# A fused adaLN, ternary FFN, long-convolution and FP8 kernel: both parts of u in one moving operand, the step decay on GpSimd, transposes between the down products

## The chip, the cores and the metric

One Trainium2 chip (trn2), all 8 cores. Each core runs the same program on its own eighth of the work: 16 of the 64 batch entries and 16 of the 32 channels. The metric is the device time of the slowest core, in microseconds.

## What is computed

The reference works on x of shape 64 x 32 x 512 (batch, channel, time), in two layers.

```python
x = x + ffn0(einsum('bct,bcd->bdt', x, W[cond]))          # layer 0
#   ffn0(v) = (silu(v @ gate.T) * (v @ up.T)) @ down.T     ternary weights with scales, 512 -> 1792 -> 512
x = x + ffn1(cond1(x))                                     # layer 1
#   cond1(u): K[h, l] = 2 Re sum_n Ct[h, n] exp(dtA[h, n] * l)      (64 states, 512 lags)
#             y = causal convolution of u with K along time, + u * D, masked by a length per batch entry
#   ffn1(v):  a = fp8(v / s_in) * s_in, b = fp8(w / s_w) * s_w, out = a @ b.T, then fp8(out / s_out) * s_out
```

## The kernel before

A core holds 256 rows (16 batch entries x 16 channels) of 512 times, as two row tiles of 128. It is written by hand, one block of instructions for each engine, with semaphores between them; so each engine runs its list in the written order, and a wait holds up all that stands behind it on the same engine.

**Stage 1, the hidden loop (about 11 to 57 us).** The inputs are mixed (`mix`), and then 14 blocks `j` of 128 hidden units go by. For each, PE makes 16 gate and up products (`up_proj`, L918, each 128x256, activations split in a high and a low part), then the two products of the block two steps back for row tile 0 (`down_proj(0, j - 2)`, L932, 128x512). ACT applies silu (`hidden(j)`, L446) and rounds to the high part (L450); DVE multiplies by the up half (L571, called `hidden(j)` on DVE too; this document writes h5 for that of j = 5); GpSimd subtracts for the low part (`hidden_low`, L354). The weights come by 14 loads of 768 KB that GpSimd issues, the later six each behind a `hidden_low` (`LOAD_AT`). Between these, the engines make the convolution kernel from the state-space parameters, by the tables `side_work` and `work_before`: on DVE rates, angles, the exponential of the step decay (`ssm_step_decay`, j = 0 and 1), phases, output gain, scale, factors (j = 5), and after PE's `conv_kernel` (L950, j = 7) the kernel's two float16 parts (`kernel_parts`, L759 and L760, with a permuted output), which SP writes to DRAM and loads again as Toeplitz tiles (`toep`). GpSimd makes `c_over_a` (L381 to L393) ahead of its first `hidden_low`, and the tables of decay powers (L364, L369) behind its second and third. ACT issues four loads in `residual_loads` (L481 to L483) behind its part of j = 5. At j = 8 to 11 DVE rounds a quarter of the FP8 weights each (`w1_rounded`). After the loop PE runs the products that are left: four blocks for row tile 1 (`DOWN_BETWEEN`), the last two for row tile 0, and then ten blocks for row tile 1 (22 products at a stretch).

**Stage 2, the turn and the convolution (57 to 74 us).** For row tile tt, DVE scales the accumulator and adds the residual x (`residual_sums`, L836 and L838, in halves), ACT sums the magnitudes of x1 (`magnitudes`, L509), DVE forms a power of two for each row (L844 to L847) and scales the rows into `z` (L849). PE transposes them (`turn`, L965) and spreads the powers (L971); ACT writes the first float16 part of u (`first_part`, L513) and DVE the second (`second_parts`, L854). `convolve(tt)` (L985) makes 96 products: for each of 8 channels and 4 diagonal blocks `d`, kernel part 0 by u part 0, part 0 by part 1, and part 1 by part 0. The moving operand has 64, 48, 32 or 16 columns. GpSimd multiplies the mask and gain by the row powers (L435, 128x512) into `unscale_m`.

**Stage 3, the FP8 product (70 us to the end).** DVE takes a half of the convolution out of PSUM, times `unscale_m` (`conv_values`, L804), and splits it: `clip_small` (L797), `coarse` (L794), `fine_small` (L800); ACT makes the fourth piece (`coarse_small`, L529). `last_product(tt)` (L999) makes 2 x 12 products. ACT scales the result (L533), DVE and ACT split it once more, PE joins the parts through an identity (`join_outputs`, L1009), and DVE adds x1 (`rows_out`, L809). Row tile 0 goes out by ACT's queue, row tile 1 by SP's in two halves.

## Time and profile before

| | us |
|---|---|
| median of 3 runs (lowest, highest) | 88.19 (87.3, 88.42) |
| time of the profiled execution | 86.5 |
| span of its slowest core (core 3), first to last instruction | 84.6 |
| spans of the eight cores | 83.2 to 84.6 |
| PE, DVE, ACT, POOL busy on core 3 | 72.1, 62.4, 27.1, 29.2 |
| time of the profiled execution that lies outside the span of core 3 | 1.9 |

Times in the views are microseconds from the span's start on that core. A row of a timeline has start, duration (of several instructions from the first start to the last end), engine, line, operation, output<-input with shapes, count, and in brackets how long the engine was idle before it and who ended that. An instruction can start while the one ahead of it on the same engine still writes, so starts lie closer than durations.

### The profile page before, as it was taken

Reading aid. Unit: us, or ns where it says so; the run is one execution under the profiler, and the core shown is the slowest. Engines: PE = TensorE matmul, PEld = TensorE weight load, DVE = VectorE, ACT = ScalarE, POOL = GpSimd, SP = SyncE. Lnnn points to the kernel's source line nnn. Section 1 sums busy time; section 2 is a strip of 40 time slices with the busy share of each in tenths; the row PEclk is TensorE's granted clock in tenths of the full one; section 3 lists DMA queues with packets and bytes.
Section 4 is the critical chain, followed back from the end, with each engine's and each line's share of the span. In section 5 each row is a group of like instructions: output and inputs, shape, how many; then the busy total and the mean of one; then the engine's idle time right before and its main releaser. Section 6 shows DMA issues by size and latency. Waiting matters only on the chain.

```text
span 84.6 us, 1949 instructions; the slowest of 8 cores (83.2 to 84.6 us)
## 1 busy us (share of the span) xinstructions
PE 72.1 (85%) x727; PEld 64.2 (76%) x727; DVE 62.4 (74%) x196; ACT 27.1 (32%) x72; POOL 29.2 (35%) x59
## 2 busy tenths in 40 slices
PE   5999989459999992999969999659999979999830
PEld 5998978359899991999849798437778978988610
DVE  0598874898999999279999999557506779965670
ACT  0700054312304630493751321312203422547500
POOL 5399110657499434061430404391003206000000
PEclk9999999999999999999999999995699999999999
DMA  0699999999999999999999469999972000000015
GB/s 10 98 246 308 330 306 359 310 369 306 337 343 354 340 336 315 355 315 309 314 279 337 165 183 352 199 314 279 341 246 97 4 0 8 0 0 8 0 58 190
DMA packets 5770, 19.08 MB, mean 225 GB/s; under 512 B 1144, under 2 KB 1664, under 8 KB 5632
## 3 DMA queue, kind: packets, MB, share of 16 engines
q0 software_dynamic: 2160, 11.01, 40.6%
q1 hardware_dynamic: 2320, 6.12, 25.4%
q10 hardware_dynamic: 1280, 1.82, 7.9%
q8 instruction: 6, 0.10, 0.4%
q14 instruction: 4, 0.03, 0.1%
HBM read 18.38 MB, written 0.57 MB: 224 GB/s over the span
## 4 chain that ended last, share of the span: by engine, by line
DVE 31%; PE 28%; DMA 18%; issue 9%; ACT 5%; ACTq 4%; POOL 2%; DVEq 1%
DMA ffn_weights<-weights 15%; PE acc L932 9%; DVE x_in L571 6%; DVE w_exp L779 4%; PE ps_gate L985 4%; PE ps_gate L918 4%; PE ps_up L918 3%; DVE w_raw L780 3%; PE ps_misc L999 3%; PE acc L999 3%; DMA cond_in<-cond_w 3%; DVE w_exp L778 2%; DVE u L854 2%; ACT x_in L446 2%; DVE w_raw L777 2%
## 5 line engine op out<-in xcount | busy, mean ns | idle before, releaser
L932 PE MATMUL acc<-ffn_weights 128*128 128x512 f32 x56 | 17.2, 434 | 1.7 <-POOL ffn_weights L354 0.8
L354 POOL TENSOR_TENSOR ffn_weights<-x_in,ffn_weights 128x256 fp32r<-128x256 f32 x13 | 10.3, 790 | 21.6 <-ACT ffn_weights L450 21.6
L932 PEld LDWEIGHTS acc<-ffn_weights 128*128 128x128 f32 x56 | 10.6, 208 | 4.3 <-ACT ffn_weights L450 1.2
L450 ACT ACTIVATE ffn_weights<-x_in 128x256 fp32r<-128x256 f32 x14 | 5.9, 420 | 22.9 <-DVE x_in L571 22.7
L918 PE MATMUL ps_gate<-y_hi,ffn_weights 128*128 128x256 f32 x56 | 9.6, 294 | 3.5 <-DMA ffn_weights<-weights 3.2
L918 PEld LDWEIGHTS ps_gate<-y_hi,ffn_weights 128*128 128x128 f32 x56 | 7.9, 188 | 6.1 <-DMA ffn_weights<-weights 5.4
L571 DVE SCALAR_TENSOR_TENSOR x_in<-ps_up,param,x_in 128x256 f32<-128x256 f32 x14 | 6.7, 478 | 4.5 <-ACT x_in L446 4.4
L918 PE MATMUL ps_up<-y_hi,ffn_weights 128*128 128x256 f32 x56 | 8.9, 281 | 0.0
L918 PE MATMUL ps_gate<-y_lo,ffn_weights 128*128 128x256 f32 x56 | 8.9, 280 | 0.0
L918 PE MATMUL ps_up<-y_lo,ffn_weights 128*128 128x256 f32 x56 | 8.8, 280 | 0.0
L446 ACT ACTIVATE x_in<-ps_gate,param 128x256 f32<-128x256 f32 x14 | 6.4, 460 | 4.7 <-issue 3.2
L957 PE MATMUL ps_gate<-ones 128*128 128x128 bf16 x73 | 6.8, 281 | 1.0 <-POOL ones L406 1.0
L918 PEld LDWEIGHTS ps_up<-y_lo,ffn_weights 128*128 128x128 f32 x56 | 7.6, 188 | 0.0
L918 PEld LDWEIGHTS ps_gate<-y_lo,ffn_weights 128*128 128x128 f32 x56 | 7.6, 188 | 0.0
L918 PEld LDWEIGHTS ps_up<-y_hi,ffn_weights 128*128 128x128 f32 x56 | 7.6, 188 | 0.0
L957 PEld LDWEIGHTS ps_gate<-ones 128*128 128x128 bf16 x73 | 6.6, 133 | 1.0 <-POOL ones L406 1.0
L350 POOL DMA_DIRECT2D ffn_weights<-weights x13 | 7.2, 574 | 0.0
L435 POOL TENSOR_TENSOR w_exp<-w_raw,x_in 128x512 f32<-128x512 f32 x2 | 2.6, 1286 | 11.4 <-ACT x_in L517 11.4
L797 DVE TENSOR_SCALAR w_exp<-x_in 128x256 f32<-128x256 f32 x8 | 3.0, 373 | 2.4 <-ACT x_in L533 2.4
L985 PEld LDWEIGHTS ps_gate<-u,toep 128*128 128x128 f16 x96 | 3.3, 118 | 0.3 <-DVE u L854 0.3
L985 PEld LDWEIGHTS ps_up<-u,toep 128*128 128x128 f16 x96 | 3.3, 118 | 0.3 <-DVE u L854 0.3
L854 DVE TENSOR_TENSOR u<-ps_misc,u 128x256 f16<-128x256 f32 x3 | 1.2, 418 | 3.2 <-ACT u L513 3.2
(172 smaller groups left out, 125.7 us busy)
## 6 DMA issues: line engine op xcount, KB each, us to landing
ffn_weights<-weights POOLq DMA_DIRECT2D x13, 768.0 KB, 17.2
toep<-conv_kernel_padded SPq DMA_DIRECT2D x8, 512.0 KB, 8.6
w_raw<-w SPq DMA_DIRECT2D x1, 1024.0 KB, 11.1
x_in<-x_mix SPq DMA_DIRECT2D x2, 256.0 KB, 5.5
x_in<-x_mix ACTq DMA_DIRECT2D x2, 256.0 KB, 7.0
ffn_weights<-weights POOLq DMA_DIRECT2D x1, 512.0 KB, 7.8
x_residual<-x_mix ACTq DMA_DIRECT2D x2, 256.0 KB
ffn_weights<-weights POOLq DMA_DIRECT2D x1, 256.0 KB, 10.3
```

Of the source, the lines that this page charges most:

```text
L350: pool.dma_start(w_all[:, j, :, :], weights[j, :, :, :]).then_inc(s_w[j], 16)
L354: nc.gpsimd.tensor_tensor(h_lo[:, j, :], act_h[:, j % HBUFS, :], h_hi[:, j, :].bitcast(F32), ALU.subtract).then_inc(s_hlo, 1)
L446: A(act_h[:, j % HBUFS, :], pg[j % 2][:, 0:ROWS], ACT.Silu, scale=gate_sc[:, j:j + 1]).then_inc(s_silu, 1)
L450: A(h_hi[:, j, :], act_h[:, j % HBUFS, :], ACT.Copy).then_inc(s_hhi, 1)
L571: V.scalar_tensor_tensor(act_h[:, j % HBUFS, :], pu[j % 2][:, 0:ROWS], up_sc[:, j:j + 1], act_h[:, j % HBUFS, :], ALU.mult, ALU.mult).then ...
L779: step(V.tensor_scalar(e, e, FP8_MIN_NORMAL, ROUND_E4M3, ALU.max, ALU.mult))
L797: return V.tensor_scalar(dst, zv, SMALL, -SMALL, ALU.min, ALU.max)
L918: last = M(ps[:, 0:ROWS], w[:, j, k, :], (y_hi, y_lo)[part][:, k, :], start=(part == 0 and k == 0), stop=(part == 1 and k == KT - 1))
L932: last = M(acc[tt][:, :], h[:, j, tile_cols(tt)], down_w[:, j, :], start=(j == 0 and part == 0), stop=(j == NJ - 1 and part == 1))
L957: M(ps[:, 0:P], ones[:, :], ones[:, :], start=True, stop=True)
L985: last = M(ps[:, hn, d:KT, :], toep[:, kp, hs, T - (d + 1) * P:T - d * P, hn], u[:, part, h, 0:KT - d, :], start=(d == 0 and (kp, part) == ...
L999: last = M(last_banks[tt][n][:, 0:T // 2], q[:, c, tile_cols(tt)], w1_q[:, c, half_cols(n)], start=(i == 0 and c == 0), stop=(i == len(par ...
```

## The change

1. The step decay's exponential moves from DVE (`ssm_step_decay_start`, `ssm_step_decay`) to GpSimd (`step_decay`), between `a_squared` and `c_by_a`, thus ahead of the first `hidden_low`. Each of its operations waits for the one before. DVE's side work is dealt out again, the decay tables come one step earlier (`DECAY_AT`), `channel_bound` on PE and `ssm_trig` on ACT move by a step, and `residual_loads` goes from j = 5 to j = 6.
2. ACT writes the kernel with channels last, so that `kernel_parts` reads and writes without a permutation. The shift in the exponent's integer is replaced by a product with 2^23 in the instruction before.
3. The row's power of two is taken from the magnitudes of the scaled product plus those of the residual (`residual_magnitudes`), not from those of their sum. The products go to `z`, the sums to `x1`.
4. `DOWN_BETWEEN` is 5, and `turn(0)` stands after down product block 9 of row tile 1, with blocks 10 to 13 behind it. The 12 warm-up products before `convolve(0)` are gone.
5. The convolution has 64 products for a row tile: kernel part 0 by both parts of u as one moving operand (128, 96, 64 or 32 columns), into two halves of the bank, and kernel part 1 by u part 0. ACT copies the second half of the bank to `low` (`conv_low`), and DVE adds it to the first before it multiplies.
6. Row tile 0 is joined between the two halves of `last_product(1)`; the output of row tile 0 goes by SP, the last half by ACT.

```diff
-        DECAY_AT = {1: (0, 3), 2: (3, 5)}
+        DECAY_AT = {0: (0, 3), 1: (3, 5)}
-        DOWN_BETWEEN = 4
+        DOWN_BETWEEN, TURN_AT = 5, 10
...
+            def step_decay():
+                v, kk, r, p, t = rate[:, :, :], s_k[:, :, :], s_r[:, :, :], s_p[:, :, :], s_t[:, :, :]
+                power = s_int[:, :, :]
+                pool.wait_ge(s_rate, 2)
+                after(TS(v, v, -87.0, 88.0, ALU.max, ALU.min))
...
+                for n in range(6, 0, -1):
+                    after(TS(p, p, 1.0 / math.factorial(n), None, ALU.add))
+                    after(TT(p, p, r, ALU.mult))
+                after(TS(t, p, 1.0, None, ALU.add))
+                TT(e_pow[:, 0, :, :], t, power.bitcast(F32), ALU.mult).then_inc(s_e1, 1)
...
+            a_squared()
+            step_decay()
             c_by_a()
...
-            side_work = {0: (ssm_half_angle,), 4: (ssm_trig,), 5: (residual_loads,), 7: (lambda: w1_scaled(0, 1),),
+            side_work = {0: (ssm_half_angle,), 3: (ssm_trig,), 6: (residual_loads,), 7: (lambda: w1_scaled(0, 1),),
...
+            def conv_low(tt, n):
+                act.wait_ge(s_conv, 2 * tt + n + 1)
+                act.wait_ge(s_wq, KT)
+                A(halves(low, tt)[n], by_rows(conv_banks[2 * tt + n][:, HS * KT * B:]), ACT.Copy).then_inc(s_low, 1)
...
             def conv_values(tt, n):
                 dve.wait_ge(s_conv, 2 * tt + n + 1)
-                return mark(V.tensor_tensor(halves(z, tt)[n], by_rows(conv_banks[2 * tt + n][:, 0:HS * KT * B]),
-                                            halves(unscale_m, tt)[n], ALU.mult))
+                dve.wait_ge(s_low, 2 * tt + n + 1)
+                high = by_rows(conv_banks[2 * tt + n][:, 0:HS * KT * B])
+                step(V.tensor_tensor(halves(z, tt)[n], high, halves(low, tt)[n], ALU.add))
+                return mark(V.tensor_tensor(halves(z, tt)[n], halves(z, tt)[n], halves(unscale_m, tt)[n], ALU.mult))
...
-            side_work = {0: (ssm_angles, scale_factors, ssm_step_decay_start), 1: (ssm_step_decay, ssm_output_gain),
-                         2: (ssm_phases,), 3: (ssm_reduce,), 4: (ssm_scale, channel_gain), 5: (ssm_factors,), 6: (static_mask,),
-                         7: (kernel_skip, kernel_parts)}
+            side_work = {0: (ssm_angles, scale_factors), 1: (ssm_phases,), 2: (ssm_reduce,), 3: (ssm_output_gain,),
+                         4: (ssm_scale, channel_gain), 5: (ssm_factors,), 6: (static_mask,), 7: (kernel_skip, kernel_parts)}
...
                 for n in range(2):
-                    step(V.tensor_tensor(x1[:, tt, half_cols(n)], acc[tt][:, half_cols(n)], down_row[:, half_cols(n)], ALU.mult))
-                    dve.wait_ge(s_xr[tt], 16)
-                    V.tensor_tensor(x1[:, tt, half_cols(n)], x1[:, tt, half_cols(n)], xr[:, tt, half_cols(n)], ALU.add
+                    V.tensor_tensor(z[:, tt, half_cols(n)], acc[tt][:, half_cols(n)], down_row[:, half_cols(n)], ALU.mult
+                                    ).then_inc(s_prod, 1)
+                for n in range(2):
+                    dve.wait_ge(s_prod, 2 * tt + n + 1)
+                    V.tensor_tensor(x1[:, tt, half_cols(n)], z[:, tt, half_cols(n)], xr[:, tt, half_cols(n)], ALU.add
                                     ).then_inc(s_x1, 1)
...
+                            def both_parts():
+                                return M(ps[:, :, hn, d:KT, :], toep[:, 0, hs, shifts, hn], u[:, :, h, 0:KT - d, :],
+                                         start=(d == 0), stop=(d == KT - 1))
+                            def kernel_rest():
+                                return M(ps[:, 0, hn, d:KT, :], toep[:, 1, hs, shifts, hn], u[:, 0, h, 0:KT - d, :],
+                                         start=False, stop=False)
...
-            last_product(last)
+            last_product(last, (0,))
             pe.wait_ge(s_eye, 1)
-            for tt in range(TILES):
-                for n in range(2):
-                    join_outputs(tt, n)
+            for n in range(2):
+                join_outputs(0, n)
+            last_product(last, (1,))
+            for n in range(2):
+                join_outputs(last, n)
```

PE, from the last up products of the hidden loop to the first products of the convolution, before (`acc` are the down products' banks, `ps_misc<-eye_f,x_in` the transposes, `ps_up<-ones` the warm-up):

```order
L918 MATMUL ps_up<-y_lo,ffn_weights 128x256 x4
L932 MATMUL acc<-ffn_weights 128x512 x34
L965 MATMUL ps_misc<-eye_f,x_in 128x128 x4
L971 MATMUL ps_gate<-eye_f,row_pow 128x128
L957 MATMUL ps_up<-ones 128x128 x12
L985 MATMUL ps_up<-u,toep 128x4x16 x3
L985 MATMUL ps_up<-u,toep 128x3x16 x3
```

The same place after:

```order
L977 MATMUL ps_up<-y_lo,ffn_weights 128x256 x4
L991 MATMUL acc<-ffn_weights 128x512 x26
L1024 MATMUL ps_misc<-eye_f,x_in 128x128 x4
L991 MATMUL acc<-ffn_weights 128x512 x8
L1030 MATMUL ps_gate<-eye_f,row_pow 128x128
L1046 MATMUL ps_up<-u,toep 128x8x16
L1050 MATMUL ps_up<-u,toep 128x4x16
```

Eight down products now stand between the transposes and the convolution, the warm-up is gone, and a pair of products takes the place of three.

DVE, from the scaled rows of row tile 1 to the quantized halves of row tile 1, before (`w_exp` is the memory of `unscale_m` and `low`, `x_in` that of `z`):

```order
L849 TENSOR_SCALAR x_in<-x,row_scale 128x256 x2
L804 TENSOR_TENSOR x_in<-ps_up,w_exp 128x4x64
L854 TENSOR_TENSOR u<-acc,u 128x8x32
L854 TENSOR_TENSOR u<-ps_misc,u 128x8x32
L804 TENSOR_TENSOR x_in<-ps_up,w_exp 128x4x64
L797 TENSOR_SCALAR w_exp<-x_in 128x4x64
```

The same place after:

```order
L905 TENSOR_SCALAR x_in<-x,row_scale 128x256
L858 TENSOR_TENSOR x_in<-ps_up,w_exp 128x4x64
L859 TENSOR_TENSOR x_in<-x_in,w_exp 128x4x64
L910 TENSOR_TENSOR u<-acc,u 128x8x32
L910 TENSOR_TENSOR u<-ps_misc,u 128x8x32
L858 TENSOR_TENSOR x_in<-ps_up,w_exp 128x4x64
L859 TENSOR_TENSOR x_in<-x_in,w_exp 128x4x64
L849 TENSOR_SCALAR w_exp<-x_in 128x4x64
```

Each half now takes two operations: L858 with one input in PSUM, and L859 with both inputs in SBUF.

POOL, from the end of its first loads to its first low part, after (before, the three `a_squares` rows were followed at once by `over_a`):

```order
L400 TENSOR_TENSOR a_squares<-a_squares 128x8
L419 TENSOR_SCALAR rate<-rate 128x16
L420 TENSOR_SCALAR step_multiple<-rate 128x16
...
L432 TENSOR_TENSOR exp_powers<-step_term,step_power 128x16
L433 TENSOR_TENSOR grow_t<-step_poly,step_power 128x8
L434 TENSOR_SCALAR grow<-step_power 128x8
L435 TENSOR_TENSOR grow<-grow,grow_t 128x8
L407 TENSOR_TENSOR over_a<-decay_dt,a_squares 128x8
...
L365 TENSOR_TENSOR ffn_weights<-x_in,ffn_weights 128x256
```

The 26 operations of `step_decay`, L419 to L435, are new here, in front of the first low part (L365).

## Rows read from the trace of the kernel before

**Rows 1.** Chain of waits that ended last, core 3: start, us, what

```profile
56.72 6.86 PE acc L932 x22
...
70.53 3.37 PE ps_gate L985 x96
73.90 1.32 PE acc L999 x12
```

**Rows 2.** Timeline of POOL, core 3

```profile
10.76 0.20 POOL L384 TENSOR_TENSOR a_squares<-a_squares 128x8 f32<-128x8 f32 x1
...
16.10 0.22 POOL L390 TENSOR_TENSOR c_prod<-param,over_a 128x16 f32<-128x16 f32 x1
16.40 0.20 POOL L392 TENSOR_TENSOR c_over_a<-c_prod 128x8 f32<-128x8 f32 x1
...
19.32 0.78 POOL L354 TENSOR_TENSOR ffn_weights<-x_in,ffn_weights 128x256 fp32r<-128x256 f32 x1 [1.33 <-ACT ffn_weights L450]
...
21.28 0.59 POOL L350 DMA_DIRECT2D ffn_weights<-weights  x1
23.09 0.73 POOL L354 TENSOR_TENSOR ffn_weights<-x_in,ffn_weights 128x256 fp32r<-128x256 f32 x1 [1.22 <-ACT ffn_weights L450]
...
26.44 0.75 POOL L354 TENSOR_TENSOR ffn_weights<-x_in,ffn_weights 128x256 fp32r<-128x256 f32 x1
...
64.74 1.28 POOL L435 TENSOR_TENSOR w_exp<-w_raw,x_in 128x512 f32<-128x512 f32 x1 [7.25 <-ACT x_in L517]
```

**Rows 3.** Timeline of ACT, core 3

```profile
30.87 0.42 ACT L450 ACTIVATE ffn_weights<-x_in 128x256 fp32r<-128x256 f32 x1 [0.90 <-DVE x_in L571]
...
34.46 0.47 ACT L446 ACTIVATE x_in<-ps_gate,param 128x256 f32<-128x256 f32 x1 [3.17 <-issue]
...
35.89 0.46 ACT L446 ACTIVATE x_in<-ps_gate,param 128x256 f32<-128x256 f32 x1
...
37.95 0.45 ACT L446 ACTIVATE x_in<-ps_gate,param 128x256 f32<-128x256 f32 x1
```

**Rows 4.** Timeline of DVE, core 3

```profile
30.36 0.48 DVE L571 SCALAR_TENSOR_TENSOR x_in<-ps_up,param,x_in 128x256 f32<-128x256 f32 x1
...
39.27 0.45 DVE L571 SCALAR_TENSOR_TENSOR x_in<-ps_up,param,x_in 128x256 f32<-128x256 f32 x1
...
57.52 0.42 DVE L836 TENSOR_TENSOR x<-acc,down_row 128x256 f32<-128x256 f32 x1 [0.95 <-PE acc L932]
57.98 0.42 DVE L838 TENSOR_TENSOR x<-x,x_residual 128x256 f32<-128x256 f32 x1
...
60.47 0.62 DVE L849 TENSOR_SCALAR x_in<-x,row_scale 128x256 f32<-128x256 f32 x2
...
65.37 0.93 DVE L838 TENSOR_TENSOR x<-x,x_residual 128x256 f32<-128x256 f32 x1
...
73.94 0.42 DVE L804 TENSOR_TENSOR x_in<-ps_gate,w_exp 128x256 f32<-128x256 f32 x1
...
74.84 0.29 DVE L800 TENSOR_SCALAR q_fine_small<-w_exp 128x256 bf16<-128x256 f32 x1
```

**Rows 5.** Timeline of PE, core 3

```profile
33.84 1.94 PE L950 MATMUL ps_misc<-fac_lo,fac_hi 64*16 64x32 f32 x64 [1.55 <-DVE fac_hi L749]
...
63.42 0.60 PE L965 MATMUL ps_misc<-eye_f,x_in 128*128 128x128 f32 x4
...
65.06 3.36 PE L985 MATMUL ps_up<-u,toep 128*128 128x64 f16 x96 [0.16 <-DVE u L854]
```

**Rows 6.** Timeline of PE, core 5

```profile
58.03 5.27 PE L932 MATMUL acc<-ffn_weights 128*128 128x512 f32 x22 [0.43 <-DVE ffn_weights L786]
...
70.28 3.37 PE L985 MATMUL ps_gate<-u,toep 128*128 128x64 f16 x96 [0.15 <-DVE u L854]
```

**Rows 7.** Spans of the cores: us, mean granted clock

```profile
core 5: 84.3 us, clock 0.974
```

**Rows 8.** Windows, core 3: stretch, length, busy PE, PEld, DVE, ACT, POOL, PEclk, DMA, GB/s

```profile
58.00:60.00 2.00, 2.00 (x6) 1.58 (x5) 1.35 (x5) 1.02 (x4) 0.00 (x0) 0.50 0.89 330
```

More of the change, by code:

```diff
@@ L163, in build_program @@
         e_int = pair("exp_power", I32)
+        s_k, s_r, s_p, s_t = (pair(n) for n in ("step_multiple", "step_rest", "step_poly", "step_term"))
+        s_int = pair("step_power", I32)
         angle_k, half_trig, a_sq, over_a, c_prod, c_prod2, c_over_a = (
@@ L373, in decay_tables, with after, a_squared @@
                     done += 1
+            taken = [0]
+            def after(ins):
+                taken[0] += 1
+                ins.then_inc(s_ps, 1)
+                pool.wait_ge(s_ps, taken[0])
+            def a_squared():
+                a_re, w_im = decay_dt[:, 0, :], par[:, 2, :]
+                pool.wait_ge(s_rate, 1)
+                after(TT(a_sq[:, 0, :], a_re, a_re, ALU.mult))
+                after(TT(a_sq[:, 1, :], w_im, w_im, ALU.mult))
+                TT(a_sq[:, 0, :], a_sq[:, 0, :], a_sq[:, 1, :], ALU.add).then_inc(s_asq, 1)
             def c_by_a():
@@ L519, in _ @@
             for tt in range(TILES):
+                residual_magnitudes(tt)
+            for tt in range(TILES):
                 for n in range(2):
                     magnitudes(tt, n)
+                if tt:
+                    conv_low(0, 0)
                 for n in range(2):
@@ L854, in second_parts @@
                     V.tensor_tensor(u_chunks(1, tt, n), turned(tt, n), u_chunks(0, tt, n), ALU.subtract).then_inc(s_u1, 1)
+            dve.wait_ge(s_xs, TILES)
+            step(V.tensor_scalar(x_base[:, :], x_sum[:, :], POW2_MIN, None, ALU.max))
+            for tt in range(TILES):
+                dve.wait_ge(s_xr[tt], 16)
             residual_sums(0)
@@ L888, in _ @@
                 quantized(last, n, conv_values(last, n))
-            for tt in range(TILES):
-                for n in range(2):
-                    output_parts(tt, n)
-                if tt > 0:
-                    for n in range(2):
-                        rows_out(tt - 1, n)
+            for tt, n in ((0, 0), (0, 1), (last, 0)):
+                output_parts(tt, n)
+            for n in range(2):
+                rows_out(0, n)
+            output_parts(last, 1)
             for n in range(2):
@@ L995, in last_product @@
                 parts = (q_coarse, q_fine_small, q_coarse_small)
-                for n in range(2):
+                for n in ns:
                     for i, q in enumerate(parts):
@@ L1040, in _ @@
                 down_proj(0, j)
-            for j in range(DOWN_BETWEEN, NJ):
+            for j in range(DOWN_BETWEEN, TURN_AT):
                 down_proj(last, j)
@@ L1046, in _ @@
             turn(0)
+            for j in range(TURN_AT, NJ):
+                down_proj(last, j)
             pe.wait_ge(s_silu, NJ)
@@ L1058, in _ @@
             pe.wait_ge(s_wq, KT)
[L1059 removed]
+            last_product(0, (0, 1))
             pe.wait_ge(s_pc, TILES)
[L1061 removed]
+            last_product(last, (0,))
             pe.wait_ge(s_eye, 1)
[L1063 to L1065 removed]
+            for n in range(2):
+                join_outputs(0, n)
+            last_product(last, (1,))
+            for n in range(2):
+                join_outputs(last, n)
 def constants():
```

135 lines of the change are left out of this document (73 added, 62 removed).

## Prediction

> **What bounds the kernel now.** I read the chain of waits first, then the timelines of the engines in the stretches that it names. The chain holds the whole of PE's last part: the 22 down products, the second convolution, and four groups of 12 FP8 products [rows 1]. So a first look says that PE is the bound and that fewer products help. The timelines say otherwise for two stretches. At the end of the hidden loop the chain comes out of DVE's list: h5 starts at 30.36 and h8 at 39.27, and from h8 on DVE's list (h and a quarter of the FP8 weights for each block) runs without a gap until the last hidden blocks, so that the start of h8 sets the instant D = 57.52 at which the accumulator of row tile 0 is ready and DVE scales its first half [rows 4]. I call V the start of the second convolution: 70.53 on core 3 [rows 1]. Between D and V the products are interrupted twice, for the way accumulator, residual, magnitudes, scale, transpose, two parts of u.
>
> Core 3 is not the clean pattern: its 22 products took 6.86 us [rows 1], with a granted clock of 0.50, the 1.2 GHz level, between 58 and 60 [rows 8], and those of core 5 took 5.27 [rows 6]. Core 5 lies 0.3 us below it in span, 84.3 against 84.6 [rows 7]. I take core 5 as the base for the sum. Its D is 58.03 + 0.80 = 58.83 (0.80 is D less the start of the 22 products on core 3, 57.52 - 56.72), its V is 70.28 [rows 6], so D to V is 11.45, and V to the end of the span is 84.3 - 70.28 = 14.02.
>
> **Part 1, the hidden loop: D moves by +0.9.** GpSimd takes the step decay. Its third `a_squares` operation starts at 10.76, and a dependent step of 16 columns takes 0.30 (16.10 to 16.40) [rows 2]. No row of before shows a TENSOR_SCALAR on GpSimd; the nearest is that product of 0.22 at the same width, and I take 0.30 for a step of either kind (ends 0.21, a bare operation with no wait, and 0.50, a step with twice the operation's 0.22). The first step starts about 11.05; 22 of them come before the decay itself, 6.6 us, to 17.7; with the three for the growth, six of `c_by_a` and 0.4 for meetings with DVE's 384-wide phases, the first low part starts at 20.4. A low part with three decay tables behind it takes 21.28 - 19.32 = 1.96, the load's issue 0.59, a low part with the other two tables and a load 26.44 - 23.09 = 3.35 [rows 2]. So the second starts at 23.0, the third at 26.3, and it is done at about 27.5 with another 0.4 of meetings. PE wants it at about 26.5 for the down product of block 2. PE thus reaches h5's up products late and h5 starts at about 30.1, where it was 30.36 [rows 4]. Up to here the 4 us that DVE is rid of and the delay on GpSimd cancel: the chain ran on DVE in j = 0 and 1, and now PE waits for GpSimd in j = 2 and 4. The weight loads 8 to 10 are issued 1 to 5 us later, behind a queue of several loads, which I cost at nothing; if that cover is gone, PE waits for them at j = 8.
>
> From h5 to h8: the factors are ready 33.84 - 30.36 = 3.5 later [rows 4, 5], at 33.6, and PE's wait of 1.55 for them [rows 5] goes, but PE has arrived late by about as much. h6 and its high part follow, at about 34.0. Now ACT issues the four loads here: high part to next silu takes 34.46 - 30.87 = 3.59, of which 3.17 is issue [rows 3]. So silu 7 starts at 37.6 where it was 35.89. Before, h8 came 39.27 - 35.89 = 3.38 behind silu 7, held by the kernel's parts with their permuted output. Without the permutation it is held by silu 8 instead, 37.95 - 35.89 = 2.06 behind silu 7 [rows 3], and about 0.5 more. So h8 starts at 37.6 + 2.55 = 40.15: 0.9 later. If the contiguous parts gain nothing it is 1.7; if the issue is short or h5 comes earlier it is 0. `DOWN_BETWEEN` 5 costs or gives nothing where DVE ends the wait, since PE is idle there.
>
> **Part 2, D to V: -1.0.** ACT can take the magnitudes of a half as soon as it is scaled, 0.46 earlier (57.52 to 57.98 [rows 4]), and the second half follows at once; I take 0.75 for both. The scaled rows, 60.47 - 57.52 = 2.95 behind D [rows 4], come at D + 2.2, and the transposes at D + 2.7 (0.36 for the first half, 0.14 to PE). PE gets there at D - 0.80 + 12 products of 0.234 = D + 2.0 and idles 0.7. The magnitudes of the residual cost nothing: ACT has no other work between its last high part and these; without that cover they would stand before D on DVE's list, which waits for them. From transpose to convolution it was 65.06 - 63.42 = 1.64 [rows 5]; the eight down products (1.9) now hide that and the warm-up, and the convolution starts at D + 5.25 (D + 5.95 on core 5). The down products end at D + 5.0, and row tile 1 begins on DVE at D + 5.3. Here the next delay stands: GpSimd's product for row tile 0 (1.28 long [rows 2]) runs from D + 5.75 to D + 7.05, and DVE's residual sum, whose inputs are both in SBUF, took 0.93 against 0.42 when it met that product (65.37 against 57.98 [rows 4]); its end was 0.28 after GpSimd's. So the two sums end at D + 7.7, the scaled rows start at D + 8.3, and V follows them by 0.5 (half a scaling and PE's start, as above) and 1.65, at D + 10.45. That is 1.0 less than 11.45. Without the meeting it would be D + 9.65.
>
> The row alone shows one sum beside one product. The Trainium skill (SBUF — State Buffer, "SBUF: two separate sides") makes a rule of it: VectorE with two SBUF inputs and a GpSimd operation that reads SBUF take a port pair in turn, each for its whole instruction. By it the new L859 waits too, and the new L858, with one input in PSUM, does not; without it the sum would be some 1.1 lower.
>
> The 64 products themselves: 96 took 3.36 less the last one's tail, about 0.0335 each whatever their columns. 128 columns take 0.055, 96 take 0.04, the other six of a channel 0.035 each: 2.4 a tile against 3.2 (2.2 if all cost as now, 2.8 if columns add). In row tile 0 this is hidden behind DVE's list.
>
> **Part 3, V to the end: +0.9.** PE ends the second convolution at V + 2.4, where FP8 products started at 73.90 - 70.53 = V + 3.4 [rows 1]. But DVE and ACT have four more operations each. DVE's half of row tile 0 is now two dependent operations, and L859 meets GpSimd's second product; all of row tile 0 is quantized at V + 2.6, and PE starts at V + 2.65. Only then can ACT copy the low half of row tile 1 (V + 2.5 to 2.95). A half on DVE took 74.84 + 0.29 - 73.94 = 1.19 [rows 4] and takes 0.45 more; the two end at V + 6.2. PE needs them at V + 5.3 (24 products of 0.11 [rows 1]) and waits 1.0. ACT reaches the results of row tile 0 only at V + 6.15, behind its work for row tile 1, so their output parts are ready at V + 8.15, and PE, done with the first half of row tile 1 at V + 7.6, waits again, 0.2 between the joins. Its last 12 products end at V + 9.8; they ended at 73.90 + 4 x 1.32 = V + 8.65 before. Behind them 5.4 follow; 0.3 of that goes, as fewer row sums queue. The end is 0.9 later behind V.
>
> **Sum.** +0.9 - 1.0 + 0.9 = +0.8 on core 5: 85.1, which is 0.5 above the 84.6 of the slowest core. The profiled execution took 86.5, 1.7 under the median of 88.19; the same 0.5 on the median gives 88.7.
>
> **The rivals.** *Faster: the waits that I put on DVE don't form.* D stays (the whole of part 1 gives 0), L838's heir does not meet GpSimd's product (-1.8 in part 2), and DVE keeps up in part 3 (0). That is -1.8, less 0.3 for the base: 88.19 - 2.1 = 86.1. For it: DVE had row tile 1 quantized at 74.84 + 0.29 = 75.13 [rows 4], 1.4 before PE took it up at 73.90 + 2 x 1.32 [rows 1]. Against it: it needs all three, and the meeting is in a row.
>
> *Slower: GpSimd's chain.* Each 0.1 that a step takes above 0.30 adds 2.2 us before the first low part, and PE and h5 to h8 hang on that in full, since nothing between has slack left. At 0.40 the time is 90.9. It decides from 0.36 a step on (88.7 + 1.3 is 2% above before). For it: the TENSOR_SCALARs have no row, and DVE's wide operations stand in its way. Against it: the two-input product of the same width takes 0.22.
>
> *Slower: the granted clock.* PE idles 0.7 before the transposes and 1.0 amid the FP8 products. Core 3 lost 6.86 - 5.27 = 1.6 in one stretch of 22 products; the same in a new place gives 90.3.
>
> *The change doesn't do what it says:* if a product with 128 columns cost two of 64, PE would be where it was, and only 0.3 would be lost, as DVE hides it. It is within the forecast.
>
> **How the numbers follow.** Forecast 0.50, faster rival 0.22, GpSimd's chain 0.18, clock 0.10. Two per cent, about what a measurement of this kernel can tell from no change, is 1.76. The faster rival gives the 0.22 for faster. The two slower ones give 0.28, of which 0.02 stays under 2%. The range goes from the faster rival's 86.0 to 91.0, just above the chain at 0.40.
>
> **What would show it.** Right: on GpSimd 22 steps of 0.30 and a first low part at 20 to 21; PE waiting for it in j = 2 and 4; 3 us of issue on ACT ahead of silu 7, and h8 near 40; PE idle just before the first transposes; one residual sum of row tile 1 near 1 us; PE idle between the two FP8 tiles. Wrong: h8 before 39, or FP8 products without a gap from V + 2.4 on.

## The result and the profile after

| | before | after |
|---|---|---|
| median (lowest to highest), us | 87.75 (87.24 to 88.42, 4 runs) | 89.7 (89.65 to 90.04, 4 runs) |
| ratio of the times | | 1.024, 95% interval 1.014 to 1.034 |
| profiled execution, us | 86.5 | 90.04 |
| spans of the eight cores | 83.2 to 84.6 | 86.4 to 88.2 |
| start of h5, mean of eight cores | 30.40 | 33.26 |
| start of h8, mean | 39.52 | 43.48 |
| D (first scaled product of row tile 0), mean | 57.80 | 61.81 |
| D to V (start of the second convolution), seven of eight cores before, all after | 11.39 to 11.45 | 10.48 to 10.50 |
| V to the end of the span | 14.06 to 14.74 | 15.22 to 15.34 |

The change is slower, by 2.4% in the ratio (interval 1.4 to 3.4%). I name the same instants as in the prediction. Core 3 is shown again; its D to V of 13.01 before held the clock fall of [rows 1, 8], and its V to end is 15.3.

GpSimd, core 3, after (start, us, instruction). These rows answer to [rows 2].

```profile
11.08 0.20 POOL L400 TENSOR_TENSOR a_squares<-a_squares 128x8 f32<-128x8 f32 x1
11.37 0.28 POOL L419 TENSOR_SCALAR rate<-rate 128x16 f32<-128x16 f32 x1
...
15.60 0.25 POOL L429 TENSOR_SCALAR step_poly<-step_poly 128x16 f32<-128x16 f32 x1
15.93 0.22 POOL L430 TENSOR_TENSOR step_poly<-step_poly,step_rest 128x16 f32<-128x16 f32 x1
16.24 0.25 POOL L429 TENSOR_SCALAR step_poly<-step_poly 128x16 f32<-128x16 f32 x1
...
18.29 0.54 POOL L431 TENSOR_SCALAR step_term<-step_poly 128x16 f32<-128x16 f32 x1
18.91 0.22 POOL L432 TENSOR_TENSOR exp_powers<-step_term,step_power 128x16 f32<-128x16 f32 x1
...
21.84 0.72 POOL L365 TENSOR_TENSOR ffn_weights<-x_in,ffn_weights 128x256 fp32r<-128x256 f32 x1
...
24.39 0.75 POOL L365 TENSOR_TENSOR ffn_weights<-x_in,ffn_weights 128x256 fp32r<-128x256 f32 x1
...
27.22 0.74 POOL L365 TENSOR_TENSOR ffn_weights<-x_in,ffn_weights 128x256 fp32r<-128x256 f32 x1
27.90 0.57 POOL L361 DMA_DIRECT2D ffn_weights<-weights  x1
28.49 0.75 POOL L365 TENSOR_TENSOR ffn_weights<-x_in,ffn_weights 128x256 fp32r<-128x256 f32 x1
```

From 11.37 to 18.91 there are 22 steps, 0.34 each; a TENSOR_SCALAR is 0.33 from start to start and a TENSOR_TENSOR 0.31, and the one that takes 0.54 met an operation of DVE. The first low part starts at 21.84. From then on GpSimd has no idle time up to 29: the first three low parts of the loop (21.84, 24.39, 27.22) come 5.1, 5.1 and 4.1 later than before (16.72, 19.32, 23.09 on this core), by its own list.

TensorE and VectorE, core 3, after; in brackets the idle time before a row and who ended it.

```profile
22.70 0.74 PE L991 MATMUL acc<-ffn_weights 128*128 128x512 f32 x2 [2.89 <-POOL ffn_weights L365]
...
26.65 0.62 PE L991 MATMUL acc<-ffn_weights 128*128 128x512 f32 x2
...
30.52 0.18 PE L1000 MATMUL ps_misc<-gain,ones 64*128 64x8 bf16 x2 [1.36 <-DVE gain L773]
```

```profile
26.85 0.48 DVE L634 SCALAR_TENSOR_TENSOR x_in<-ps_up,param,x_in 128x256 f32<-128x256 f32 x1 [5.20 <-PE ps_up L977]
27.25 0.75 DVE L763 TENSOR_TENSOR grow_t<-half_trig,exp_powers 128x8 f32<-128x8 f32 x1
28.04 0.60 DVE L764 SCALAR_TENSOR_TENSOR grow<-grow_t,half_trig 128x8 f32<-128x8 f32 x1
...
33.41 0.48 DVE L634 SCALAR_TENSOR_TENSOR x_in<-ps_up,param,x_in 128x256 f32<-128x256 f32 x1
...
41.12 0.48 DVE L634 SCALAR_TENSOR_TENSOR x_in<-ps_up,param,x_in 128x256 f32<-128x256 f32 x1 [3.76 <-ACT x_in L490]
...
42.64 1.10 DVE L812 TENSOR_TENSOR k_parts<-k_all,k_parts 16x512 f16<-16x512 f32 x1
43.68 0.47 DVE L634 SCALAR_TENSOR_TENSOR x_in<-ps_up,param,x_in 128x256 f32<-128x256 f32 x1
```

The granted clock around that wait (columns as in [rows 8]):

```profile
22.00:24.00 2.00, 1.30 (x6) 1.25 (x7) 0.00 (x0) 0.00 (x0) 1.84 (x7) 0.80 1.07 353
24.00:26.00 2.00, 2.00 (x11) 2.00 (x10) 0.00 (x0) 0.48 (x1) 1.87 (x5) 0.50 1.03 333
```

PE waits 2.89 for the first low part and is then granted 0.50, the 1.2 GHz level: one hidden block takes from 22.70 to 26.65, 3.95, where a block at the full clock takes 2.36 (from 33.09 to 35.45, the starts of two L991 groups). So the wait costs another 1.6 behind it. The wait was 2.61 to 3.89 on seven cores. On core 4 it was 0.30, but PE had waited 2.80 for weights just before, and its clock was at 0.50 from 20 to 22. Then DVE's L763 and L764 take 0.75 and 0.60 instead of 0.17, as they stand beside GpSimd's low part (27.22) and load issue (27.90), and PE's two `gain` products, in their new place at j = 4, wait 1.36 for them.

ScalarE, core 3, after, for [rows 3]:

```profile
37.26 0.42 ACT L494 ACTIVATE ffn_weights<-x_in 128x256 fp32r<-128x256 f32 x1 [2.09 <-DVE x_in L634]
37.27 1.68 ACTq L526 DMA_DIRECT2D x_residual<-x_mix  x2
38.99 0.75 ACTq L527 DMA_DIRECT2D eye_f<-eye  x1
39.77 0.62 ACTq L528 DMA_DIRECT2D down_row<-down_s  x1
40.50 0.48 ACT L490 ACTIVATE x_in<-ps_gate,param 128x256 f32<-128x256 f32 x1 [2.82 <-issue]
```

Silu 7 starts 3.24 behind the high part of h6 (3.59 before), and h5 to h8 takes 10.27 (8.91 before, 10.05 predicted). h8 starts with no idle time behind `kernel_parts` (L812, until 43.74), so that these still hold it; silu 8 (ACT, 42.69) had ended by 43.14.

VectorE and TensorE from D on, core 3, after, for [rows 4 to 6]:

```profile
62.01 0.76 DVE L889 TENSOR_TENSOR x_in<-acc,down_row 128x256 f32<-128x256 f32 x2
62.68 0.75 DVE L893 TENSOR_TENSOR x<-x_in,x_residual 128x256 f32<-128x256 f32 x2
...
64.16 0.62 DVE L905 TENSOR_SCALAR x_in<-x,row_scale 128x256 f32<-128x256 f32 x2
...
67.17 0.76 DVE L889 TENSOR_TENSOR x_in<-acc,down_row 128x256 f32<-128x256 f32 x2 [0.89 <-PE acc L991]
67.84 1.83 DVE L893 TENSOR_TENSOR x<-x_in,x_residual 128x256 f32<-128x256 f32 x2
...
70.33 0.62 DVE L905 TENSOR_SCALAR x_in<-x,row_scale 128x256 f32<-128x256 f32 x2
...
72.94 0.81 DVE L859 TENSOR_TENSOR x_in<-x_in,w_exp 128x256 f32<-128x256 f32 x1
```

```profile
64.66 0.63 PE L1024 MATMUL ps_misc<-eye_f,x_in 128*128 128x128 f32 x4 [0.49 <-DVE x_in L905]
...
70.82 0.41 PE L1024 MATMUL acc<-eye_f,x_in 128*128 128x128 f32 x2 [1.11 <-DVE x_in L905]
...
75.61 0.60 PE L1069 MATMUL acc<-w_q,q_coarse 128*128 128x256 bf16 x4 [0.56 <-ACT q_coarse_small L588]
...
79.30 0.60 PE L1069 MATMUL acc<-w_q,q_coarse 128*128 128x256 bf16 x4 [0.91 <-ACT q_coarse_small L588]
```

```profile
67.75 1.31 POOL L479 TENSOR_TENSOR w_exp<-w_raw,x_in 128x512 f32<-128x512 f32 x1 [5.81 <-ACT x_in L571]
72.18 1.29 POOL L479 TENSOR_TENSOR w_exp<-w_raw,x_in 128x512 f32<-128x512 f32 x1 [3.12 <-ACT x_in L571]
```

The first GpSimd product runs from 67.75 to 69.06, and the two residual sums beside it take 1.83 instead of 0.75 (row tile 0 at 62.68): 1.08 lost on the path to V. The second one meets L859: 0.81 instead of 0.43. PE idles 0.49 before the first transposes, 1.11 before the second ones, and 0.91 between the FP8 tiles.

The difference of the spans (3.6) is larger than that of the medians (1.95), since the profiled execution of before (86.5) lies below all four that make its median. Slow executions, in most of which half of the chip runs behind the other half, count in the medians but not in the ratios (6 of 13, 9 of 11 and 14 of 17 of before on the later chips, 7 of 11 of `old_front` and 5 of 6 of `both_again`, with the profiled ones of these two), so that a ratio can lie above the quotient of the medians beside it. The ratio of after to before was 1.024 here and 1.036 (1.025 to 1.048) on another chip.

### The profile page after: what moved, and what is told of

Its sections match the earlier page's. It is cut to its first block, busy times and chain, and to the rows that moved or that the text cites. A ratio compares the mean times of both kernels' runs of the same rounds, so it can differ in the third digit from the quotient of the medians.

```text
span 88.2 us, 1825 instructions; the slowest of 8 cores (86.4 to 88.2 us)
## 1 busy us (share of the span) xinstructions
PE 70.2 (80%) x651; PEld 62.6 (71%) x651; DVE 61.0 (69%) x183; ACT 29.9 (34%) x80; POOL 36.0 (41%) x85
## 4 chain that ended last, share of the span: by engine, by line
DVE 47%; issue 13%; PE 12%; POOL 11%; ACT 7%; ACTq 3%; DMA 3%; DVEq 0%; POOLq 0%
DVE x_in L634 4%; DVE w_exp L831 4%; PE acc L991 3%; DVE w_raw L832 3%; DMA ints<-int_in 3%; DVE x L893 3%; DVE x_in L859 2%; DVE w_exp L830 2%; PE ps_gate L977 2%; POOL step_poly L429 2%; DVE x_in L858 2%; DVE x_in L889 2%; PE acc L1069 2%; DVE cond_prod L648 2%; POOL step_poly L430 2%
## 5 line engine op out<-in xcount | busy, mean ns | idle before, releaser
L991 PE MATMUL acc<-ffn_weights 128*128 128x512 f32 x56 | 16.5, 415 | 5.3 <-POOL ffn_weights L365 4.5
L365 POOL TENSOR_TENSOR ffn_weights<-x_in,ffn_weights 128x256 fp32r<-128x256 f32 x13 | 10.4, 800 | 21.6 <-ACT ffn_weights L494 21.5
L991 PEld LDWEIGHTS acc<-ffn_weights 128*128 128x128 f32 x56 | 9.6, 192 | 7.8 <-issue 6.6
L977 PEld LDWEIGHTS ps_gate<-y_hi,ffn_weights 128*128 128x128 f32 x56 | 9.0, 198 | 3.3 <-DMA ffn_weights<-weights 2.0
L977 PE MATMUL ps_gate<-y_lo,ffn_weights 128*128 128x256 f32 x56 | 9.5, 292 | 0.0
L977 PEld LDWEIGHTS ps_gate<-y_lo,ffn_weights 128*128 128x128 f32 x56 | 8.1, 198 | 0.1
L831 DVE TENSOR_SCALAR w_exp<-w_exp 128x512 f32<-128x512 f32 x4 | 3.4, 844 | 0.1
L849 DVE TENSOR_SCALAR w_exp<-x_in 128x256 f32<-128x256 f32 x8 | 2.3, 290 | 1.6 <-ACT x_in L592 1.5
L588 ACT ACTIVATE q_coarse_small<-w_exp 128x256 fp8e4<-128x256 f32 x4 | 1.7, 417 | 4.6 <-DVEq L931 4.6
L968 PE MATMUL acc<-mix_w,x_in 128*128 128x128 f32 x16 | 2.6, 285 | 0.4 <-DMA x_in<-x_mix 0.4
```

Source lines behind the costliest of these rows:

```text
L365: nc.gpsimd.tensor_tensor(h_lo[:, j, :], act_h[:, j % HBUFS, :], h_hi[:, j, :].bitcast(F32), ALU.subtract).then_inc(s_hlo, 1)
L831: step(V.tensor_scalar(e, e, FP8_MIN_NORMAL, ROUND_E4M3, ALU.max, ALU.mult))
L977: last = M(ps[:, 0:ROWS], w[:, j, k, :], (y_hi, y_lo)[part][:, k, :], start=(part == 0 and k == 0), stop=(part == 1 and k == KT - 1))
L991: last = M(acc[tt][:, :], h[:, j, tile_cols(tt)], down_w[:, j, :], start=(j == 0 and part == 0), stop=(j == NJ - 1 and part == 1))
```

## The experiments

Theory A: the loss is made in the hidden loop by GpSimd's longer list, and the convolution adds some. Theory B: the loss comes behind V. All kernels start from the change, but for the one that is named otherwise; D, V and h are means over eight cores of the profiled execution.

### Items 1 and 5 of the change undone, apart and together

`old_front`: the exponential is back on DVE, with its deal of side work.

```diff
-            step_decay()
             c_by_a()
-            side_work = {0: (ssm_half_angle,), 3: (ssm_trig,), 6: (residual_loads,), ...
+            side_work = {0: (ssm_half_angle,), 4: (ssm_trig,), 5: (residual_loads,), ...
```

> The changed kernel with part 1 undone: the step decay's exponential back on DVE in j = 0 and 1, its decay tables, the ScalarE and PE side work and the four loads (at j = 5) as before; all else as changed. Theory A (GpSimd's chain delays the hidden loop, and with it D, the first scaled product of row tile 0): D falls back from about 61.8 to about 57.9, D to V stays 10.5 and V to the end 15.0, so the time falls by 3 to 4 us from the changed kernel's 89.7, to 86 or 87. Theory B (the loss is in stage 3, where DVE and ScalarE have four more operations each, and D's delay is mostly slack): the time stays within 0.7 of 89.7.

Measured: 86.98 (85.64 to 88.54) beside 87.53 for before, ratio 0.998 (0.994 to 1.003). D 58.88, D to V 10.48, V to end 14.8 to 15.4 (mean 14.97). The time has the size that theory A forecast (86 to 87); D came 1.0 later than its 57.9, 0.4 of it by core 3, whose D was 61.40 behind a wait of 2.88 for weights.

`old_conv`: 96 products, one DVE operation a half, no `low`.

```diff
-                step(V.tensor_tensor(halves(z, tt)[n], high, halves(low, tt)[n], ALU.add))
-                return mark(V.tensor_tensor(halves(z, tt)[n], halves(z, tt)[n], halves(unscale_m, tt)[n], ALU.mult))
+                return mark(V.tensor_tensor(halves(z, tt)[n], by_rows(...), halves(unscale_m, tt)[n], ALU.mult))
```

> The changed kernel with the 96 products of the convolution and the single multiplication on DVE, without ScalarE's copy of the low half; all else as changed. Theory A: D stays near 61.8; V to the end falls by 0.9 or so, D to V by nothing, so 88.8. Theory B: the time falls by 1.5 to 2 us to about 88.

Measured: 89.21 (88.89 to 89.37), ratio 1.025 (1.018 to 1.032). D stays at 61.85, D to V at 10.47; V to end falls from 15.28 to 14.16.

`old_front_conv`: both.

> Both undone: what is left of the change are the magnitudes from the product and the residual, the transposes between the down products, the unpermuted kernel parts and the order of the last products. Theory A: D 57.9, D to V 10.5, V to the end 14.1 or less: 1 us under the kernel before. Theory B: as before or better by the same; the two differ in the runs above.

Measured: 86.03 (85.32 to 86.84), ratio 0.986 (0.975 to 0.997). D 58.28, D to V 10.48, V to end 14.07 to 14.80 (mean 14.27).

`front_alone`: the kernel before with the new front only.

> The kernel before with part 1 alone: the step decay on GpSimd, the tables, side work and loads as changed (the kernel's parts still permuted). Theory A: h5 3 us later than 30.4, D 4 to 5 us later, and the time 3 to 4.5 us over the kernel before. Theory B: within 1 us of the kernel before.

Measured: 90.84 (90.6 to 91.06), ratio 1.044 (1.037 to 1.051). D 61.85 (57.80 in before), D to V 11.4 on seven cores, V to end 14.07 to 14.74.

What follows: D, D to V and V to end move independently, each with its own part of the change. The front puts D later in each pair: by 4.0 (before, `front_alone`), 3.6 (`old_front_conv`, `old_conv`) and 2.9 (`old_front`, the change); the turn and the magnitudes take 0.9 off D to V; the 64-product convolution adds 1.1 behind V with the new front and 0.7 with the old one, and 0.95 in the medians with the old front (86.98 to 86.03). Theory B has its share, but A the larger one. With the new front the 1.1 can't be seen in the ratios to before (1.025 for `old_conv`, 1.024 for the change), and nothing here says why.

### What in the front costs 4 us

`inter`: the first low part is put into the chain, behind its ninth step, where its input has just come.

```diff
-            def step_decay():
+            def step_decay(meanwhile):
...
+                meanwhile()
                 for n in range(6, 0, -1):
...
-            step_decay()
+            step_decay(lambda: hidden_low(0))
```

> The change with GpSimd's first low part of the hidden loop moved ahead of the decay's polynomial (after the first 9 steps of the chain) and all else kept. Theory A (the chain stands ahead of the first low part, TensorE waits 3.5 us for it in front of tile 2 and then runs at a granted clock of 0.50 for some 2 us, and that is most of the 4.0 us by which the first scaled down product, D, comes later): the wait goes, the clock stays at 0.9 or more there, D comes 2.0 to 3.5 us earlier (58.5 to 60 instead of 62), and the kernel takes 87.0 to 88.0. What then stays is the later decay itself (h5 waits for the growth factors, the kernels for c over A). Rival B (the front is late because the decay's factors end late, whatever stands in between): the chain now ends 2.2 later still, so h5 and the silu of tile 7 come later and D stays at 62 or rises to 63; the kernel takes 89.5 to 90.5.

Measured: 90.74 (90.48 to 91.34), before on that chip 88.66 (86.47 to 90.21); D 62.12. Theory A as put there is refuted: h3 starts at 22.3 instead of 26.5, yet h5 is at 33.6 (33.3). D and the time are near the rival's (62 to 63, 89.5 to 90.5), but it is not the decay's late factors that PE waits for. The wait has moved on by one low part. TensorE and GpSimd, core 3:

```profile
26.60 1.19 PE L993 MATMUL acc<-ffn_weights 128*128 128x512 f32 x2 [5.06 <-POOL ffn_weights L365]
27.59 1.05 PE L979 MATMUL ps_gate<-y_hi,ffn_weights 128*128 128x256 f32 x4
```

```profile
15.37 0.74 POOL L365 TENSOR_TENSOR ffn_weights<-x_in,ffn_weights 128x256 fp32r<-128x256 f32 x1 [1.30 <-ACT ffn_weights L496]
...
25.70 0.75 POOL L365 TENSOR_TENSOR ffn_weights<-x_in,ffn_weights 128x256 fp32r<-128x256 f32 x1
...
28.53 0.74 POOL L365 TENSOR_TENSOR ffn_weights<-x_in,ffn_weights 128x256 fp32r<-128x256 f32 x1
```

The second low part now starts at 25.70 (24.39 after), PE waits 5.06 for it in one piece, and its granted clock is 0.50 from 24 to 30. The list had also to wait 1.30 for the early input. So it is not the place of the chain but the sum of GpSimd's list, up to the low part that PE is then short of, that holds the loop.

`short_chain`: the polynomial is of degree 3; four terms, eight steps, are left out of the computation.

```diff
-                after(TS(p, r, 1.0 / math.factorial(7), None, ALU.mult))
-                for n in range(6, 0, -1):
+                after(TS(p, r, 1.0 / math.factorial(3), None, ALU.mult))
+                for n in range(2, 0, -1):
```

> The change with the polynomial of the decay's exponential of degree 3 instead of 7 (four terms, and with them 8 of GpSimd's dependent steps, are left out), all else kept. Theory A (GpSimd's work ahead of and between the low parts is what the front of the hidden loop waits for, whatever its order): the chain ends 8 x 0.32 = 2.6 us earlier, the first low part starts at 19.5 to 20 instead of 22.1, TensorE's wait in front of it falls from 3 to 3.5 to under 1, and D comes 2.5 to 4 us earlier (58 to 59.3). In the timed runs part of it is given back, since at that pace the weights that arrive from 40 to 52 us are waited for again on some cores: 87.5 to 88.7 where the kernel before takes 87.5. Rival B (something behind the chain, the later factors or the silu of tile 7, sets D): h5 comes earlier, but D by less than 1, and the time stays within 0.5 of the change's.

Measured: 88.52 (87.63 to 88.58), before on that chip 88.48 (86.17 to 89.32), the change itself 89.9; ratios 1.016 (0.995 to 1.037) and 1.036 (1.025 to 1.048). The first low part starts at 18.42 on core 3, h5 at 30.13 and D at 58.70, 3.2 earlier than in the change beside it (61.89).

GpSimd and TensorE, core 3:

```profile
18.42 0.84 POOL L365 TENSOR_TENSOR ffn_weights<-x_in,ffn_weights 128x256 fp32r<-128x256 f32 x1
...
19.41 0.71 PE L991 MATMUL acc<-ffn_weights 128*128 128x512 f32 x2 [0.21 <-POOL ffn_weights L365]
...
22.74 0.70 PE L991 MATMUL acc<-ffn_weights 128*128 128x512 f32 x2 [0.73 <-POOL ffn_weights L365]
...
25.96 0.18 PE L1000 MATMUL ps_misc<-gain,ones 64*128 64x8 bf16 x2 [0.63 <-DVE gain L773]
```

On this core the waits are 0.2 to 0.7 and the mean granted clock is 1.000 over its whole span. Eight steps of 0.33 are 2.6 us, but the first low part comes 3.2 earlier in the mean of eight cores (18.76 against 21.93 in the change beside it): on core 3 L431 and L409 also take 0.25 and 0.28, where they took 0.54 and 0.51 in the change. D gains 3.2 with it, one for one. The third low part comes only 2.4 earlier and h5 3.3, so some 0.9 of the gain arises behind GpSimd's list, where the clock fall and the other waits are; how much of it is the clock's isn't separated. With this run and `inter`, theory A holds in the form that the length of GpSimd's list sets D. The 0.9 that is left to before (57.80) arises between h5 and h8 (10.23 here, 9.12 in before), where the residual loads stand.

`res5` and `inter_res5`: the residual loads stand behind the tile of j = 5 again, in the change and in `inter`.

```diff
-            side_work = {0: (ssm_half_angle,), 3: (ssm_trig,), 6: (residual_loads,), ...
+            side_work = {0: (ssm_half_angle,), 3: (ssm_trig,), 5: (residual_loads,), ...
```

> The change with ScalarE's issues of the residual loads back behind tile 5 of the hidden loop (from behind tile 6), all else kept. Theory A (their 2.95 us of issue stands ahead of the silu of tile 7 and with it ahead of h7, which VectorE waits 3.89 us for): h5 to h8 shrinks from 10.4 to 9.0 to 9.6, D comes 0.8 to 1.4 us earlier, and the kernel takes 88.4 to 89.0. Rival B (ScalarE is late at tile 7 for the decay's silu and kernels, and the issues only fill a wait for the late factors): h5 to h8 stays within 0.3 of 10.4 and the time within 0.3 of the change's 89.7.

> Both of the two edits before: the first low part inside the decay chain, and the residual loads behind tile 5. Theory A (the two costs stand one after the other): the gains add up to 3 to 4 us of D, D at 58 to 59 as with the decay on VectorE, and the kernel takes 86.3 to 87.3. Rival B (behind tile 5 the loads meet the wait for the later factors, so that only one of the two counts): D at 60 or later and 88 or more.

Measured on the chip of `inter`: 90.14 (90.02 to 90.55) and 89.86 (88.94 to 90.57). In `res5` h5 to h8 is 9.2 to 9.3 on seven cores, where it was 10.2, and D 60.59, so the loads' new place costs about 0.9 in D (the other 0.3 to 0.4 is h5's, at 32.84, ahead of the loads). Core 6 has 10.5, the latest D (62.66) and the longest span of all, 88.4 where the others have 85.6 to 86.7: there ACT's issue of the load of `eye_f` (L527) took 2.83, where it took 0.95 on core 0, silu 6 stood behind it, and so the slowest core had none of the gain. The times of this chip, beside other runs of before, can't be set against the change's 89.7 to so small a difference. In `inter_res5` h5 to h8 is 9.2 too and D 60.71: what `inter` does is worth nothing again. Neither reached the time that theory A put; `inter_res5` is where its rival B had it (D at 60 or later, 88 or more).

### Where the gain of a faster front goes

`change_again` is the change, timed beside the others; `both_again` is `old_front_conv` once more.

> The change itself, beside the others on one chip. Theory A (the late front hides the arrival of the weights): no wait for a weight transfer behind 40 us on any core, D at 61 to 62.5, and times that hardly vary (under 1 us from lowest to highest), where the kernel before varies by 2 us or more. Rival B (the small spread was chance): waits for transfers behind 40 us on some cores, and a spread like that of before.

> The change with the decay's exponential back on VectorE and the 96-product convolution back, once more, beside its variant with the later unscale product. Theory A: D to V 10.48, V to end 14.0 to 14.3 on most cores; TensorE waits for weight transfers between 40 and 53 us on most cores, and D varies with that from 57.5 to 62 between cores and chips; the time is 0.98 to 1.00 of before. Rival B (the 0.986 of the first time was luck of the chip): 1.00 or more.

Measured: `change_again` 89.9 (89.78 to 90.12), D 61.3 to 62.5; `both_again` 87.16 (85.44 to 87.79), D 57.1 to 59.7, before 88.48 (86.17 to 89.32). So `old_front_conv` was below before on both chips, by 1.5 and by 1.3 us in the medians; only the first has a ratio (0.986). V to end was expected at 14.0 to 14.3 on most cores of `both_again` and was so on three. It was 14.5 to 15.2 on three, and 16.5 and 16.7 on cores 0 and 2, whose granted clock was at 0.50 to 0.52 from 72 to 74.

In the kernels with an early front, TensorE waits for weights behind 40 us on most cores. In `before`, core 1 (rows of TensorE):

```profile
45.23 0.63 PE L932 MATMUL acc<-ffn_weights 128*128 128x512 f32 x2
48.94 0.74 PE L918 MATMUL ps_gate<-y_hi,ffn_weights 128*128 128x256 f32 x4 [3.07 <-DMA ffn_weights<-weights]
```

And core 6 of `late2`, below, in the same stretch:

```profile
43.57 0.74 PE L984 MATMUL ps_gate<-y_hi,ffn_weights 128*128 128x256 f32 x4 [1.64 <-DMA ffn_weights<-weights]
...
49.84 0.74 PE L984 MATMUL ps_gate<-y_hi,ffn_weights 128*128 128x256 f32 x4 [3.64 <-DMA ffn_weights<-weights]
```

In before PE runs ahead of DVE there, and D of that core, behind 3.07 of waiting, is no later than the mean (57.58, mean 57.80). In `late2` the earlier wait of 1.64 had used that lead, and D of core 6 came at 62.02. By kernel: before, `old_front` and `late2` have such waits, 0.2 to 4.7 us, on all eight cores; `old_front_conv` on six and `both_again` on seven; `late2_again` on six, `res5` on four, `short_chain` on three and `inter_res5` on two; `after`, `change_again`, `old_conv`, `front_alone` and `inter` on none. With them goes the spread of the times: 3.2 us for before on the last chip (17 executions), 0.3 for the change (4). So with the late front no trace shows a wait for them. That an earlier one is paid in full only in the executions in which they come in time, and that this is where the difference between 3.2 in D and 1.4 in the medians of `short_chain` went, fits the rows, but its slowest core had no such wait, so it is not shown.

### The meeting of GpSimd's product and the residual sums

`late2`: `old_front_conv`, with GpSimd's first product held until the rows of row tile 1 are scaled.

```diff
+                if tt == 0:
+                    pool.wait_ge(s_us, 4)
...
+            second_parts(last)
             ...first conv_values(0, 0)
-            second_parts(last)
```

> The change with the decay's exponential back on VectorE and the old 96-product convolution (86.03 measured for that), and in it GpSimd's first unscale product held back until the rows of row tile 1 are scaled, with VectorE's residual magnitudes of row tile 1 ahead of the reading of its first convolution half. Theory A (the shared port: GpSimd's product of 1.28 us blocks a VectorE sum of 0.42 us for 0.93, on the path from D to the second convolution, V): D to V goes from 10.48 to 9.6 to 9.8 and the kernel takes 85.2 to 85.6. Rival B (what bounds D to V is TensorE's own row of products and transposes, the blocked sum has slack): D to V stays at 10.3 to 10.5, and the later product delays the first quantized rows, so the kernel takes 86.0 to 87.0.

> The same with GpSimd's first unscale product held back. Theory A: D to V 10.06 once more (0.42 less), V to end the same, and the time 0.2 to 0.5 below that of the variant beside it. Rival B (the held product delays the quantized rows behind V by what it gives ahead of V): V to end longer by 0.4, and the two within 0.2 of each other.

Measured: 88.77 (88.07 to 89.28) and 87.99 (86.19 to 88.87), ratio of the second 1.001 (0.989 to 1.013). D to V is 10.05 to 10.06 on all sixteen cores, V to end 14.06 to 14.16 on ten. On the other six it is 14.4 to 17.16; the last is one of the two slowest cores of `late2`, core 4, with a granted clock of 0.50 from 74 to 76. The times of theory A (85.2 to 85.6, then 0.2 to 0.5 below `both_again`) did not come. VectorE and TensorE, core 1:

```profile
63.53 0.75 DVE L900 TENSOR_TENSOR x<-x_in,x_residual 128x256 f32<-128x256 f32 x2
...
65.00 0.61 DVE L912 TENSOR_SCALAR x_in<-x,row_scale 128x256 f32<-128x256 f32 x2
66.94 0.42 DVE L917 TENSOR_TENSOR u<-acc,u 128x256 f16<-128x256 f32 x1 [1.33 <-ACT u L564]
```

```profile
62.88 3.34 PE L1051 MATMUL ps_up<-u,toep 128*128 128x64 f16 x96
66.07 0.42 PE L1031 MATMUL acc<-eye_f,x_in 128*128 128x128 f32 x2
```

The sums take 0.75 without the product beside them, so the meeting is the cause of the 1.08. But the rows are scaled by 65.61, and PE takes them at 66.07, when its 96 products of row tile 0 end: of the 0.83 only 0.42 is won, and then PE is the bound. With 64 products, done some 1.0 earlier, all of it might be won; that was not tried. In the time the 0.42 can't be seen: D, which stands ahead of the edit, came 0.8 and 2.0 later in the two than in `both_again` and `old_front_conv`.

## Why the prediction was right or wrong

The forecast of 88.7 had the sign, and the waits behind D; the measured 89.7 is 1.0 above it. That it came so near is in part luck. One of its three terms was mis-sized by 3 us, and the spans of the slowest cores show it in full: 3.6 longer, where 0.5 was forecast. The medians moved by 1.95, since the profiled execution of before, from which the sum was made (86.5), is none of theirs.

**D moves by +0.9: the failed step. It measured +4.0** in the mean (+4.5 on core 3, and +3.0 on core 5, the base of the sum, where D before was the latest of all). Its two halves came apart. From h5 to h8 the sum was near: 10.05 predicted, 10.27 measured on core 3, and `res5` confirms that 0.9 of it is the loads' new place. Two misses cancel in it: silu 7 came 7.1 behind h5 (7.5), and h8 3.2 behind silu 7 (2.55), held not by silu 8 as predicted but still by the kernel's parts, which waited 0.39 for ACT's copies. "h5 starts at about 30.1" failed: it was 33.41.
- The chain: 22 steps of 0.30 were taken and they measured 0.34, it began 0.3 late, and the rest took 0.2 more. So the first low part came at 21.84 instead of 20.4, 1.4 of the 3.3. I had put a TENSOR_SCALAR at 0.30; that is 0.33 from start to start.
- Behind it 11.6 passed to h5 instead of 9.7. I had PE wait but kept its pace. It lost 1.6 in one block at 1.2 GHz. The clock rival named this price, 1.6, and put it at the transposes and amid the FP8 products; no such loss was seen there, and it came at the largest new wait, in j = 2. (Two cores of `both_again` and one of `late2` do show one at the FP8 products.)
- DVE's small output-gain operations, moved to j = 3, met GpSimd's low parts and cost PE 1.36 more at the new place of `channel_bound`. Neither move had a price in the sum. Against these two, the wait of 1.0 that the sum had for the third low part (27.5 against 26.5) did not form, as PE came later; that leaves the 1.9.
- "The 4 us that DVE is rid of and the delay on GpSimd cancel" was the thought behind it. DVE did get early (h1 at 16.3 instead of 18.3), but that work had lain beside PE's wait for others, while GpSimd's list was the one that PE then waited for.

**The rival "GpSimd's chain"**, with its point at 0.36 a step, is what happened, but at 0.34, short of that point: 1.4 of the 3.3 is the list, and the rest stands behind it. `short_chain` shows that D follows the first low part one for one. Of the signs named for being right, a first low part at 20 to 21, a wait for GpSimd in j = 4 and h8 near 40 did not come.

**D to V, -1.0: right.** 10.45 predicted, 10.48 to 10.50 on every core. Scaled rows at D + 2.15 (2.2), transposes at D + 2.65 (2.7), row tile 1 scaled from D + 8.3 (8.3). The sentence that the Trainium skill gives for the meeting (SBUF — State Buffer, "SBUF: two separate sides") agrees with this trace: L893 and L859, both with two SBUF inputs, waited (1.83 for two, and 0.81), and L858, with one in PSUM, took 0.42 at 72.48 beside the product of 72.18. "Without the meeting D + 9.65" was not reached, 10.05, for the bound of the 96 products in that test.

**V to the end, +0.9: right.** It was +0.96 in the mean of eight cores; core 3 had 15.27 and core 5 15.22, where 14.92 was predicted. The products took 2.4, as predicted. FP8 products began at V + 3.11 instead of V + 2.65, as they end on ACT's `q_coarse_small` of a half that L859's meeting had delayed; the wait between the tiles was 0.91 (1.0), and that between the joins 0 (0.2), but PE waited 1.17 before the last three. `old_conv` and `old_front_conv` show that the 64 products are a loss of 0.7 to 1.1 behind V as made.

**The faster rival** asked that DVE's waits don't form. They did, all three. The contiguous kernel parts did what the diff says, 0.42 and 1.10 on DVE, where they took 0.75 and 1.58, while ACT's permuted copies of two halves took 1.09 where they took 0.62.

## What to carry to other kernels

Before work is moved to an engine with idle time, add up that engine's list to the last operation that another engine waits for early, and not its busy share: here the order within that list did not help, its length did. Price a new wait of TensorE of some 3 us with what the clock takes afterwards (here 1.6 us more for 2.9 of waiting). Fewer products don't pay where the results must then pass twice through VectorE on the path of the next product.
